# Softmax attention for 5 of 36 tokens per image, gathered by rank and merged with the mixing stage

## The chip, the cores and the metric

One core of one Trainium2 chip runs the whole kernel in one launch. The metric is device time in microseconds (us), the median over runs. Engines are named as in the profile: PE is TensorE's matmul, PEld its weight load, DVE is VectorE, ACT is ScalarE, POOL is GpSimd, SP is SyncE, which issues most DMAs. All data here are 32-bit floats.

## What is computed

The kernel is a vision tower of four layers on 64 images with 36 tokens of 192 features each. The change touches one piece of layer 0, cut from the reference:

```python
scores = jax.nn.sigmoid(jnp.einsum('bld,d->bl', normed, Wr) + br)
k = max(1, int(round(ROUTE_FRAC * l)))            # 0.15 * 36 -> 5
_, idx = jax.lax.top_k(-scores, k)
attn_mask = jnp.zeros((b, l), bool).at[jnp.arange(b)[:, None], idx].set(True)
q = (normed @ Wq + bq).reshape(b, l, H, dh)       # H = 12, dh = 16
kk = (normed @ Wk + bk).reshape(b, l, H, dh)
v = (normed @ Wv + bv).reshape(b, l, H, dh)
logits = jnp.einsum('blhd,bmhd->bhlm', q, kk) / jnp.sqrt(jnp.float32(dh))
probs = jax.nn.softmax(logits, axis=-1)
ctx = jnp.einsum('bhlm,bmhd->blhd', probs, v).reshape(b, l, d)
attn_out = ctx @ Wo + bo
w = scores / (jnp.sum(scores, axis=1, keepdims=True) + 1e-06)
pooled = jnp.einsum('bl,bld->bd', w, normed)
mix_out = (normed + scores[..., None] * pooled[:, None, :]) @ Wm + bm
merged = jnp.where(attn_mask[..., None], attn_out, mix_out)
h = hidden_states + merged
```

The 5 tokens of an image with the lowest scores (ties by position) keep the attention's output, the other 31 keep the mixing output.

## The kernel before

The program is a row of stages, each a block with a barrier at its end, in the list that `program` builds (L3403 to L3414 for the two stages of the change; a layer norm, `norm_block`, stands ahead and another behind). Weights of the next stage are loaded during the stage before it: `load(sp)`, from `loader` (L3517), is the first thing that SP does in each block; it issues up to three zero fills of tables that later layers scatter into (L3521) and then one DMA per weight (L3524).

Activations lie with features on partitions: 192 features are two chunks of P = 96 partitions, all T = 2304 tokens along the free axis. A group is GB = 8 images, N = 288 tokens, and there are 8 groups.

**Mix stage** (`mix_block`, L682). TensorE forms the scores in six groups of 384 tokens, on all 96 partitions alike (L723), and ScalarE takes the sigmoid (L735); both loop over two banks. SP stores one score row to DRAM (L701) and loads it again as 64 images x 36 (L703). VectorE forms the weights w (from L750), compares all pairs of an image's scores (64 x 1296, L760 and L761), GpSimd resolves ties with a multiply (L783) and an add (L785), VectorE pools (L762, L763), sums the ranks (L766), and forms two masks of rank below and above 4.5 (L767, L768). SP stores the masks (L706) and loads them broadcast over partitions and as rows (L710 to L712). VectorE forms normed + scores * pooled (96 x 4608, L771 to L774) and sets the attention's tokens to zero in it (L776).

**Attention stage** (`softmax_attention_block`, L789). It computes attention for all 36 tokens of all images and multiplies the result by a mask. For each group TensorE projects keys and queries (L881), ScalarE adds their bias (L1012, L1021). Then the loop runs over pairs of images, 4 a group, 32 in all. For a pair, GpSimd copies x three times side by side (L841) and spreads the keys over heads with zeros elsewhere (L853); TensorE forms logits of the two images on partitions 0 to 35 and 64 to 99 (L904), values for three heads at once (L917), turns the probabilities (L928), forms the context (L941), turns it back (L952). VectorE subtracts the maximum (L1069, L1073), spreads the values (L1081), divides by the sum (L1092, L1096), adds the bias and masks (L1108). ScalarE takes the exponential (L1034) and copies the turned probabilities (L1028). Per group TensorE adds Wo (L965), Wm (L967) and the two biases (L969, by the two mask rows) in one bank per chunk, and VectorE adds the stage's input x0 (L1115).

The order is written out by hand for each engine, in its function `group`: pair p's turn, then logits of pair p + 2, values of pair p + 1, a projection or an output of a neighbouring group, and the context of pair p. The first and the last group stand outside the loop. TensorE's part:

```python
turn_context(*earlier(i, p)); turn(i, p)
logits(i, parity, p + 2, False)
values(*later(i, p, 1))
if p == 0 and not final: keys(i + 1, first)
if p == 1 and not final: queries(i + 1)
if p >= 2 and not first: out(i - 1, 1 - parity, p - 2, final)
context(i, p)
```

The prediction also names lines of other stages, as they show the length of one operation: L226 is the first matmul of the norm behind the attention, L403 a matmul of the layer's ffn with 64 rows, L1740 and L1751 narrow matmuls of layer 1, L3143 an indirect gather of rows in layer 3.

Of the kernel before, what the change touches and what calls it, by code (L numbers as in the profile page):

```python
# [681 lines left out]
def mix_block(nc, m, w, load, x, mix, work, score, mask, mask_rows, dram_score, dram_mask):  # L682


    few = max(1, int(round(0.15 * L)))
    n = WIDE
    s = carve(m.scratch[:], {"row": (B, (L,), F32), "less": (B, (L, L), F32), "equal": (B, (L, L), F32),
                             "rank": (B, (L,), F32), "low": (B, (2, L), F32), "sum": (P, (B,), F32),
                             "pooled": (P, (2, B), F32)})
    names = ("product", "score", "stored", "rows", "step", "mask", "mask_stored", "mask_loaded", "pooled",  # L690
             "compared", "ranked", "kept_loaded", "equal")
    sems = signals(nc, "mix", *names)
    S = dict(zip(names, sems))
    bl = lambda a: a.rearrange("p (b l) -> p b l", l=L)
    kept = work[:, 0, :]
    with nc.Block() as block:
        @block.sync
        def _(sp):
            load(sp)
            sp.wait_ge(S["score"], T // n + 4)  # L700
            sp.dma_start(dram_score, score[0:1, :]).then_inc(S["stored"], 16)  # L701
            sp.wait_ge(S["stored"], 16)
            sp.dma_start(s["row"], dram_score.rearrange("a (b l) -> (a b) l", l=L)).then_inc(S["rows"], 16)  # L703
# [4 lines left out]
            sp.wait_ge(S["mask_stored"], 32)  # L708
            sp.wait_ge(S["pooled"], 1)
            sp.dma_start(kept, dram_mask[1:2, :].broadcast_to([P, T])).then_inc(S["kept_loaded"], 16)  # L710
            sp.dma_start(mask, dram_mask[0:1, :].broadcast_to([P, T])).then_inc(S["mask_loaded"], 16)
            sp.dma_start(mask_rows, dram_mask).then_inc(S["mask_loaded"], 16)  # L712
            sp.wait_ge(S["mask_loaded"], 32)

        @block.tensor
        def _(pe):
            pe.wait_ge(m.loaded, m.due)
            with pe.Fori(0, T // n // 2) as i:
                for j in range(2):
                    g = 2 * i + j  # L720
                    pe.wait_ge(S["score"], g + 3)
                    for c in range(2):
                        last = nc.tensor.matmul(m.psum[0:P, j, 0:n], w["Wr"][:, c:c + 1].broadcast_to([P, P]),  # L723
                                                x[:, c, span(g, n)], start=c == 0, stop=c == 1)
                    last.then_inc(S["product"], 1)

        @block.scalar
        def _(act):
            act.sem_inc(S["score"], 4)
            act.wait_ge(m.loaded, m.due)  # L730
            with act.Fori(0, T // n // 2) as i:
                for j in range(2):
                    g = 2 * i + j
                    act.wait_ge(S["product"], g + 1)
# [54 lines left out]
def softmax_attention_block(nc, m, w, load, x, x0, mix, mask, mask_rows, dst):  # L789

    H3, PAIRS, V = 3 * L, GB // 2, 3 * DH + 3
# [2873 lines left out]
```

## Time and profile before

| what | value |
|---|---|
| median of 3 runs | 2875.6 us (2873.9 to 2876.13) |
| profiled execution, its own time | 2874.22 us |
| its span in the trace | 2872.4 us |
| mean granted clock of TensorE | 0.889 of full speed |
| busy share of the span | PE 80%, DVE 48%, ACT 38%, POOL 35% |
| PE records, PEld records | 11118, 11118 |

The profile is one execution, taken by the hardware's profiler. A group of instructions is named by its line, engine and operation, with output and input, their shape (partitions x elements) and their count. In a timeline a row gives the start and the busy time; "<-PE psum L904" behind idle time names what ended the wait. PEclk is the clock that TensorE was granted: 1.00 is its full 2.4 GHz, 0.50 is 1.2 GHz. A matmul of 32-bit floats leaves two records, a transpose one.

### The profile page before, as it was taken

Reading aid. Unit: us, or ns where it says so; the run is one execution under the profiler, and the core shown is the slowest. Engines: PE = TensorE matmul, PEld = TensorE weight load, DVE = VectorE, ACT = ScalarE, POOL = GpSimd, SP = SyncE. Lnnn points to the kernel's source line nnn. Section 1 sums busy time; section 2 is a strip of 40 time slices with the busy share of each in tenths; the row PEclk is TensorE's granted clock in tenths of the full one; section 3 lists DMA queues with packets and bytes.
Section 4 is the critical chain, followed back from the end, with each engine's and each line's share of the span. In section 5 each row is a group of like instructions: output and inputs, shape, how many; then the busy total and the mean of one; then the engine's idle time right before and its main releaser. Section 6 shows DMA issues by size and latency. Waiting matters only on the chain. (4 is left out here: it accounts for less than half of the span.)

```text
span 2872.4 us, 40962 instructions
## 1 busy us (share of the span) xinstructions
PE 2310.3 (80%) x11118; PEld 1536.3 (53%) x11118; DVE 1368.5 (48%) x2364; ACT 1099.6 (38%) x2357; POOL 1006.7 (35%) x943
## 2 busy tenths in 40 slices
PE   7876488888799969889785777774699987995895
PEld 5653266544355546654452333333488775884784
DVE  2554643312588732321567999974011115774111
ACT  0235121143666532233466666653123224221332
POOL 0000332210266511000005888864343340554565
PEclk9777697889899989899887999995799997997997
DMA  4001100010000022010000000000455543000675
GB/s 139 11 15 44 38 1 0 1 55 13 34 1 0 0 59 74 8 33 4 10 4 1 0 0 0 0 3 26 138 163 160 159 115 90 10 9 5 175 180 145
DMA packets 85227, 138.08 MB, mean 48 GB/s; under 512 B 31881, under 2 KB 63917, under 8 KB 81730
## 3 DMA queue, kind: packets, MB, share of 16 engines
q1 hardware_dynamic: 64352, 119.74, 13.1%
q0 software_dynamic: 20800, 17.47, 3.9%
q8 instruction: 31, 0.51, 0.1%
q14 instruction: 44, 0.36, 0.0%
HBM read 113.28 MB, written 22.11 MB: 47 GB/s over the span
## 5 line engine op out<-in xcount | busy, mean ns | idle before, releaser
L3298 DVE TENSOR_TENSOR scratch<-scratch,psum 128x512 f32<-128x512 f32 (+1 forms) x116 | 74.0, 638 | 482.5 <-ACT scratch L3276 482.5
L2294 POOL TENSOR_TENSOR scratch<-scratch 128x864 f32<-128x864 f32 x128 | 257.4, 2014 | 30.8 <-DVE scratch L2348 27.9
L2348 DVE TENSOR_TENSOR_SCAN scratch<-psum,scratch 128x864 f32<-128x864 f32 x128 | 250.4, 1956 | 22.0 <-POOL scratch L2274 5.1
L1406 POOL TENSOR_TENSOR scratch<-full,scratch 128x576 f32<-128x576 f32 x96 | 134.8, 1404 | 259.8 <-ACT scratch L1362 236.6
L2247 ACT ACTIVATE psum<-full,rates 128x280 f32 (+1 forms) x384 | 171.2, 489 | 113.0 <-DVE scratch L2348 113.0
L3224 PE MATMUL psum<-scratch,full 128*128 128x256 f32 (+1 forms) x928 | 212.8, 373 | 0.0
L2173 PE MATMUL psum<-scratch,identity 128*128 128x512 f32 (+1 forms) x512 | 208.5, 532 | 0.0
L3224 PEld LDWEIGHTS psum<-scratch,full 128*128 128x128 f32 (+1 forms) x928 | 162.2, 188 | 39.2 <-issue 27.6
L3143 POOL DMA_INDIRECT scratch<-rows,scratch x108 | 102.8, 952 | 213.3 <-PE psum L3206 186.6
L3276 ACT ACTIVATE scratch<-psum 128x512 f32<-128x512 f32 (+1 forms) x116 | 64.8, 558 | 246.2 <-PE psum L3228 246.2
L3239 PE MATMUL psum<-full,scratch 128*128 128x192 f32 (+1 forms) x928 | 154.6, 326 | 0.0
L3161 POOL DMA_INDIRECT sums<-scratch x92 | 139.6, 1517 | 42.4 <-issue 20.4
L1452 DVE TENSOR_TENSOR_SCAN scratch<-psum,scratch 128x288 f32<-128x288 f32 x192 | 134.8, 744 | 35.4 <-ACT psum L1378 27.7
L3239 PEld LDWEIGHTS psum<-full,scratch 128*128 128x128 f32 (+1 forms) x928 | 149.7, 180 | 0.0
L2429 POOL DMA_INDIRECT pairs<-full x108 | 107.7, 997 | 114.3 <-DVE full L2646 84.1
L2473 PE MATMUL psum<-full,weights 96*116 (+1 forms) x576 | 127.6, 383 | 0.0
L2173 PEld LDWEIGHTS psum<-scratch,identity 128*128 128x128 f32 x512 | 89.5, 190 | 67.1 <-issue 61.8
L3228 PE MATMUL psum<-scratch,full 64*128 64x256 f32 (+1 forms) x928 | 122.0, 381 | 0.0
L2287 POOL TENSOR_TENSOR scratch<-full 128x864 f32 (+1 forms) x8 | 16.3, 2036 | 295.5 <-DVEq L2312 295.5
L232 PE MATMUL psum<-scratch,mean_weights 96*96 96x288 f32 x352 | 98.6, 438 | 22.4 <-ACT scratch L249 22.4
L2473 PEld LDWEIGHTS psum<-full,weights 96*116 96x116 f32 x576 | 104.9, 182 | 21.4
L2337 DVE TENSOR_TENSOR scratch<-scratch,psum 128x864 f32<-128x864 f32 (+1 forms) x128 | 112.9, 882 | 6.2 <-ACT scratch L2234 6.2
(468 smaller groups left out, 4664.1 us busy)
## 6 DMA issues: line engine op xcount, KB each, us to landing
full<-a_w SPq DMA_DIRECT2D x24, 1152.0 KB, 5.1
full<-f_Wgu SPq DMA_DIRECT2D x22, 696.0 KB, 6.1
full<-a_w SPq DMA_DIRECT2D x24, 576.0 KB
full<-f_W SPq DMA_DIRECT2D x16, 576.0 KB, 4.1
full<-f_Wdown SPq DMA_DIRECT2D x22, 348.0 KB
sums<-zeros SPq DMA_DIRECT2D x24, 288.0 KB
scratch<-patches SPq DMA_DIRECT2D x8, 864.0 KB, 4.7
full<-sums SPq DMA_DIRECT2D x24, 288.0 KB, 5.9
```

Source lines behind the costliest of these rows:

```text
L1406: nc.gpsimd.tensor_tensor(s[f"b{p % 2}"], delta[:, part(p):part(p) + 1, span(i, N)].broadcast_to([128, 2, N]), s[f"bc{p % AHEAD}"], ALU.mu ...
L1452: nc.vector.tensor_tensor_scan(s[f"h{p % 2}"][:, e, :], a[e], s[f"b{p % 2}"][:, e, :], 0.0, ALU.mult, ALU.add).then_inc(S["scan"], 1)
L2173: last = nc.tensor.matmul(acc[:, lo:hi], m.identity[:], s[f"y{q % YS}"][:, lo:hi], start=False, stop=q == STATES - 1)
L2247: last = nc.scalar.activation(bl(a[q % 2][:, c * N:c * N + N])[:, :, 1:L], bl(dt[:, c, span(i, N)])[:, :, 1:L], ACT.Exp, scale=rates[:, c, ...
L2294: nc.gpsimd.tensor_tensor(s[f"b{q % 2}"], s["dtx"], s[f"bc{q % 2}"].broadcast_to([128, C, N]), ALU.mult).then_inc(S["b"], 1)
L2337: nc.vector.tensor_tensor(by_chunk(s[f"y{q % YS}"])[:, 0:own, :], s[f"h{q % 2}"][:, 0:own, :], m.psum[:, 7:8, 0:N].broadcast_to([128, own, ...
L2348: nc.vector.tensor_tensor_scan(flat(s[f"h{q % 2}"]), a[q % 2], flat(s[f"b{q % 2}"]), 0.0, ALU.mult, ALU.add).then_inc(S["scan"], 1)
L2473: last = nc.tensor.matmul(up(n)[:, b, q * TWO:q * TWO + TWO], each[:, c, k * chunk:k * chunk + chunk], x[:, c, span(i, TWO)], start=c == 0 ...
L3161: nc.gpsimd.indirect_dma_start(out=sums[j], in_=s[f"y{j}"][:, h, :], in_offset=None, compute_op=ALU.add, out_offset=bass.IndirectOffsetOnA ...
L3224: nc.tensor.matmul(out(q, a), wt[:, q, cols(a)], x[:, 0, :], start=a == 0, stop=False)
L3228: last = nc.tensor.matmul(out(q, a), wt[half, 2, cols(a)], x[half, 1, :], start=False, stop=a == 1)
L3239: last = nc.tensor.matmul(m.psum[0:HALF, 6 + j, h * D:h * D + D], s[f"hidden{j}"][:, k, h * HALF:h * HALF + HALF], wb[f"wd{j}"][:, k, :], ...
```

## The change

One stage, `mix_attention_block`, takes the place of both. Queries, logits, softmax, context and Wo are computed for the 5 chosen tokens of each image alone; keys and values are computed for all. To get the chosen tokens, x is turned into rows (TensorE, ScalarE) and stored to DRAM as 2304 x 192 (SP), VectorE finds for each image the token number at each rank from 0 to 4 (`slot`, `first`, `ids`), and GpSimd gathers the rows with five indirect DMAs, one per rank, for 64 images each. They are turned back (`picked`) and projected (`queries`).

Images go in 4 batches of 16. For a batch, logits are 32 matmuls: one image and one chunk of six heads, 30 columns of spread queries as weights against 36 columns of keys, on one of four strips of 32 partitions. The probabilities are turned with four transposes; the context is again 32 matmuls, of 96 columns; `own_heads` keeps each head's own 16 columns, and eight matmuls against a constant (`gather`) sum these to 5 columns per image (`turn_context`). `attended` applies Wo and yields 40 rows for 8 images. `merged` adds, for a group of 8 images, Wm times the masked mixing rows and the product of those 40 rows (and two bias rows) with a selection matrix: row r, column t is 1 where the code of token t (image * 64 + rank) equals the code of row r. The codes go through DRAM, like the masks.

Work within the stage is in straight order on each engine, without loops. The ties' multiply and add go from GpSimd to VectorE, the spreading of keys becomes one of queries. In the loader a weight without a source is memory that isn't loaded ("spare"). The stage takes 18 loaded weights and constants in one, so with one stage less the zero fills of a block move to later blocks. The diff, cut:

```diff
--- before.py
+++ after.py
-def mix_block(nc, m, w, load, x, mix, work, score, mask, mask_rows, dram_score, dram_mask):
...
-def softmax_attention_block(nc, m, w, load, x, x0, mix, mask, mask_rows, dst):
...
+def mix_attention_block(nc, m, w, load, x, x0, mix, work, score, kept, rows, bom, dram_score, dram_mask, dram_code):
...
+    FEW = max(1, int(round(0.15 * L)))
+    BATCHES, QUADS, HELD, R = 4, 2, 4, 32
+    MANY, SLOTS = B // BATCHES, GB * FEW
...
         @block.sync
         def _(sp):
             load(sp)
...
+            sp.wait_ge(S["score"], T // n)
             sp.dma_start(dram_score, score[0:1, :]).then_inc(S["stored"], 16)
...
+            sp.dma_start(s["row"], dram_score.rearrange("a (b l) -> (a b) l", l=L)).then_inc(S["own_scores"], 16)
+            for u in range(RT // 2):
+                sp.wait_ge(S["rows"], u + 1)
+                sp.dma_start(rows[2 * ROWS * u:2 * ROWS * u + 2 * ROWS, :].rearrange("(a p) d -> p a d", p=ROWS),
+                             s[f"rows{u % 4}"]).then_inc(S[f"rows_stored{u % 4}"], 16)
             sp.wait_ge(S["mask"], 1)
             for k in range(2):
                 sp.dma_start(dram_mask[k].rearrange("(b l) -> b l", l=L), s["low"][:, k, :]
                              ).then_inc(S["mask_stored"], 16)
+            sp.dma_start(dram_code[0].rearrange("(b l) -> b l", l=L), s["code"]).then_inc(S["mask_stored"], 16)
+            sp.wait_ge(S["mask_stored"], 48)
             sp.dma_start(kept, dram_mask[1:2, :].broadcast_to([P, T])).then_inc(S["kept_loaded"], 16)
...
+                sp.dma_start(s["sel"][half(hi, SLOTS), :, :], by_half(dram_code)[:, :, hi, :]
+                             .broadcast_to([SLOTS, BATCHES, N])).then_inc(S["code_loaded"], 16)
...
+            pool.wait_ge(m.loaded, m.due)
+            for j in range(4):
+                pool.wait_ge(S[f"rows_stored{j}"], 16 * len(range(j, RT // 2, 4)))
+            pool.wait_ge(S["ids"], 1)
+            for j in range(FEW):
+                nc.gpsimd.indirect_dma_start(
+                    out=s["gathered"][:, j, :], out_offset=None, in_=rows,
+                    in_offset=bass.IndirectOffsetOnAxis(ap=s["ids"][:, j:j + 1], axis=0)).then_inc(S["gathered"], 16)
+            pool.wait_ge(S["pads"], 1)
...
+                    pool.wait_ge(S["logits"], b - 1)
...
+                    pool.wait_ge(S["q_out"], c + 1)
...
+                    nc.gpsimd.tensor_tensor(
+                        s[f"qa{b % 2}"][:, c, :, 0:6 * FEW].rearrange("p b (h j) -> p b h j", h=6),
+                        q.broadcast_to([P, MANY, 6, FEW]), head.broadcast_to([P, MANY, 6, FEW]), ALU.mult
+                        ).then_inc(S["apart"], 1)
...
+            def token_rows():
+                for u in range(RT // 2):
+                    if u >= 2:
+                        pe.wait_ge(S["rows"], u - 1)
+                    for a in range(2):
+                        at = ROWS * (2 * u + a)
+                        for c in range(2):
+                            last = nc.tensor.transpose(m.psum[:, 2 + u % 2, a * D + c * P:a * D + c * P + P],
+                                                       x[:, c, at:at + ROWS], m.identity[0:P, 0:P])
+                    last.then_inc(S["turned"], 1)
+
+            def values():
+                for b in range(BATCHES):
+                    for p in range(0, GB, 2):
+                        u = (GB * b + p) // 2
+                        if u >= 2:
+                            pe.wait_ge(S["v_out"], u - 1)
+                        for a in range(2):
+                            for c in range(2):
+                                for hi in range(2):
+                                    last = nc.tensor.matmul(m.psum[half(hi, L), 4 + u % 2, a * D:a * D + D],
+                                                            x[:, c, tokens(MANY * b + GB * hi + p + a)], w["Wv"][:, c, :],
+                                                            start=c == 0, stop=c == 1)
+                        last.then_inc(S["v"], 1)
...
+            def picked():
+                pe.wait_ge(S["rows"], RT // 2)
+                pe.wait_ge(S["gathered"], 16 * FEW)
+                for c in range(2):
+                    for j in range(FEW):
+                        last = nc.tensor.transpose(m.psum[0:P, 2 + c, B * j:B * j + B],
+                                                   s["gathered"][:, j, c * P:c * P + P], m.identity[0:B, 0:B])
...
+            def logits(b):
+                pe.wait_ge(S["q_out"], 2)
+                pe.wait_ge(S["apart"], 2 * b + 2)
+                pe.wait_ge(S["k_out"], 4 * b + 4)
+                if b >= 2:
+                    pe.wait_ge(S["sub"], b - 1)
+                for q in range(QUADS):
+                    for c in range(2):
+                        for hi in range(2):
+                            for r in range(HELD):
+                                i = image(0, hi, q, r)
+                                last = nc.tensor.matmul(logit_at(b, q, c, hi)[R * r:R * r + R, :],
+                                                        s[f"qa{b % 2}"][:, c, i, :], work[:, c, tokens(MANY * b + i)],
+                                                        start=True, stop=True)
+                last.then_inc(S["logits"], 1)
...
+            def context(b):
+                pe.wait_ge(S["prob_out"], b + 1)
+                if b:
+                    pe.wait_ge(S["own"], b)
+                else:
+                    pe.wait_ge(S["v_out"], BATCHES * GB // 2)
+                for q in range(QUADS):
+                    for c in range(2):
+                        for r in range(HELD):
+                            for hi in range(2):
+                                at = combo(q, c)
+                                last = nc.tensor.matmul(
+                                    m.psum[R * r:R * r + R, CTX + hi, at * P:at * P + P],
+                                    s["turned"][half(hi, L), at, R * r:R * r + R],
+                                    s["v"][half(hi, L), b, HELD * q + r, c * P:c * P + P], start=True, stop=True)
+                last.then_inc(S["ctx"], 1)
...
+            def merged(g):
+                b, hi = divmod(g, 2)
+                if g:
+                    pe.wait_ge(S["out"], g)
...
+                pe.wait_ge(S["attended_out"], b + 1)
+                held = half(hi, SLOTS + 2)
+                for c in range(2):
+                    last = nc.tensor.matmul(m.psum[0:P, WIDE_BANK + c, 0:N], s[f"ao{b % 2}"][held, c * P:c * P + P],
+                                            s["sel"][held, b, :], start=False, stop=True)
+                last.then_inc(S["merged"], 1)
+
+            scores()
+            token_rows()
+            values()
+            picked()
+            keys(0)
+            queries()
+            for g in range(1, 5):
+                keys(g)
+            logits(0)
+            keys(5)
+            logits(1)
+            turn(0)
+            keys(6)
+            context(0)
+            keys(7)
+            turn_context(0)
+            logits(2)
+            turn(1)
+            attended(0)
+            context(1)
+            merged(0)
+            turn_context(1)
+            merged(1)
+            logits(3)
+            turn(2)
+            attended(1)
+            context(2)
+            merged(2)
+            turn_context(2)
+            merged(3)
+            turn(3)
+            attended(2)
+            context(3)
+            merged(4)
+            turn_context(3)
+            merged(5)
+            attended(3)
+            merged(6)
+            merged(7)
...
+            def token_rows():
+                for u in range(RT // 2):
+                    act.wait_ge(S["turned"], u + 1)
+                    if u >= 4:
+                        act.wait_ge(S[f"rows_stored{u % 4}"], 16 * (u // 4))
+                    nc.scalar.activation(s[f"rows{u % 4}"].rearrange("p a d -> p (a d)"), m.psum[:, 2 + u % 2, 0:2 * D],
+                                         ACT.Copy).then_inc(S["rows"], 1)
...
+            def turned(b):
+                if b:
+                    act.wait_ge(S["ctx"], b)
+                else:
+                    for j in range(2, 4):
+                        act.wait_ge(S[f"rows_stored{j}"], 16 * len(range(j, RT // 2, 4)))
+                act.wait_ge(S["prob_turned"], b + 1)
+                nc.scalar.activation(s["turned"][0:100, :, :].rearrange("p a r -> p (a r)"), m.psum[0:100, TURN, 0:512],
+                                     ACT.Copy).then_inc(S["prob_out"], 1)
...
+            scores()
+            token_rows()
+            values()
+            picked()
+            act.wait_ge(S["pooled"], 1)
+            keys(0)
+            act.wait_ge(S["bq"], 1)
+            queries()
+            nc.scalar.preload_act_table_set(EXP)
+            for g in range(1, 5):
+                keys(g)
+            exponential(0)
+            keys(5)
+            turned(0)
+            exponential(1)
+            keys(6)
+            keys(7)
+            turned(1)
+            context(0)
+            exponential(2)
+            attended(0)
+            turned(2)
+            context(1)
+            exponential(3)
+            attended(1)
+            turned(3)
+            context(2)
+            attended(2)
+            context(3)
+            attended(3)
...
+            def rank():
+
+                si = s["row"].rearrange("p (a l) -> p l a", a=1).broadcast_to([B, L, L])
+                sj = s["row"].rearrange("p (a l) -> p a l", a=1).broadcast_to([B, L, L])
+                dve.wait_ge(S["own_scores"], 16)
+                nc.vector.tensor_tensor(s["less"], sj, si, ALU.is_lt)
+                step(nc.vector.tensor_tensor(s["equal"], sj, si, ALU.is_equal))
...
+                step(nc.vector.tensor_reduce(s["rank"], s["less"], AXX, ALU.add))
...
+                step(nc.vector.tensor_reduce(s["first"], s["slot"], AXX, ALU.add))
+                nc.vector.tensor_copy(s["ids"], s["first"]).then_inc(S["ids"], 1)
...
+                nc.vector.tensor_scalar(s["code"], s["rank"], w["image"], None, ALU.add).then_inc(S["mask"], 1)
...
+            def top(b):
+
+                logit = m.psum[:, b % 2, 0:8 * L].rearrange("p (a l) -> p a l", l=L)
+                dve.wait_ge(S["logits"], b + 1)
+                nc.vector.tensor_reduce(s[f"top{b % 2}"], logit, AXX, ALU.max).then_inc(S["top"], 1)
+                if b >= 2:
+                    dve.wait_ge(S["prob_turned"], b - 1)
+                dve.wait_ge(S["top"], b + 1)
+                nc.vector.tensor_tensor(s[f"prob{b % 2}"][:, :, 0:L], logit, s[f"top{b % 2}"]
+                                        .rearrange("p (a l) -> p a l", l=1).broadcast_to([128, 8, L]),
+                                        ALU.subtract).then_inc(S["sub"], 1)
...
+            dve.wait_ge(S["score"], T // n)
+            weigh()
+            rank()
+            for j in range(2):
+                nc.vector.memset(s[f"qa{j}"][:, :, :, 6 * FEW:R], 0.0)
+            last = nc.vector.memset(s["prob0"], 0.0)
+            last.then_inc(S["pads"], 1)
+            pool_tokens()
+            mixing()
+            for j in range(2, 4):
+                dve.wait_ge(S[f"rows_stored{j}"], 16 * len(range(j, RT // 2, 4)))
+            nc.vector.memset(s["prob1"], 0.0).then_inc(S["pads"], 1)
+            dve.wait_ge(S["pads"], 2)
+            select()
+            top(0)
+            keep()
+            normalize(0)
+            top(1)
+            normalize(1)
+            own_heads(0)
+            top(2)
+            normalize(2)
+            own_heads(1)
+            add(0)
+            add(1)
+            top(3)
+            normalize(3)
+            own_heads(2)
+            add(2)
+            add(3)
+            own_heads(3)
+            for g in range(4, GROUPS):
+                add(g)
...
+               **{k: (P, (2, D), F32, a[f + k]) for k in ("Wq", "Wk", "Wv", "Wo", "Wm")},
                **{k: (P, (2,), F32, a[f + k]) for k in ("bq", "bk", "bv")},
+               "head": (P, (6,), F32, a["c_head"]), "own": (128, (P,), F32, a["c_own"]),
+               "gather": (128, (4 * few,), F32, a["c_gather"]), "slot_code": (128, (1,), F32, a["c_slot_code"]),
+               "image": (B, (1,), F32, a["c_image"]), "place": (B, (few,), F32, a["c_place"].broadcast_to([B, few])),
+               "token": (B, (L,), F32, a["c_token"]), "spare": (128, (1056,), F32, None)},
...
-                        sp.dma_start(placed[k][name], source).then_inc(m.arrived[k % 2], 16)
+                        if source is not None:
+                            sp.dma_start(placed[k][name], source).then_inc(m.arrived[k % 2], 16)
...
-            dues[k % 2] += 16 * len(weights)
+            dues[k % 2] += 16 * len([name for name, spec in weights.items() if spec[3] is not None])
```

## Rows read from the trace of the kernel before

**Rows 1.** Windows: us, busy (x instructions) by engine, granted clock, DMA share, GB/s.
```profile
271.92:323.84 51.92, 11.21 (x24) 4.91 (x24) 35.26 (x15) 7.10 (x9) 10.40 (x2) 0.60 0.24 67
...
334.00:406.00 72.00, 62.51 (x528) 43.35 (x528) 34.82 (x85) 18.60 (x37) 30.86 (x50) 1.00 0.01 1
406.00:580.80 174.80, 156.51 (x964) 101.90 (x964) 62.20 (x157) 28.42 (x56) 41.85 (x70) 0.77 0.00 0
...
273.40:279.50 6.10, 6.05 (x10) 2.79 (x11) 0.00 (x0) 2.35 (x3) 0.00 (x0) 0.50 0.81 267
...
289.80:334.00 44.20, 7.69 (x16) 4.16 (x16) 33.59 (x18) 2.78 (x4) 15.22 (x10) 0.50 0.22 61
```

**Rows 2.** Timeline, one pair: start, us, engine, line, out<-in, count [idle <-releaser].
```profile
348.93 0.43 PEld L941 LDWEIGHTS psum<-scratch 108*36 108x36 f32 x16 [0.41 <-issue]
...
350.87 0.93 PE L904 MATMUL psum<-scratch 96*36 96x216 f32 x8
...
351.73 1.55 PE L917 MATMUL psum<-weights,scratch 96*108 96x192 f32 x8
```

**Rows 3.** Timeline where the mix stage begins, TensorE, ScalarE and SyncE.
```profile
273.45 8.39 PE L723 MATMUL psum<-full,weights 96*96 x16 [9.57 <-ACTq L729]
...
276.44 1.28 ACT L735 ACT_TABLE_LOAD   x1 [4.52 <-PE psum L723]
...
277.73 0.58 ACT L735 ACTIVATE full<-psum,weights 96x384 f32 x1
...
286.71 0.23 SPq L701 DMA_DIRECT2D score_rows<-full  x1
...
288.10 0.50 SPq L703 DMA_DIRECT2D scratch<-score_rows  x1
```

**Rows 4.** Timeline where the attention stage ends and the next begins.
```profile
580.34 0.45 DVE L1115 TENSOR_TENSOR full<-psum,full 96x288 f32<-96x288 f32 x1 [4.83 <-PE psum L969]
...
581.94 1.27 PE L226 MATMUL psum<-full,mean_weights 96*96 x2 [1.64 <-PEq L60]
```

**Rows 5.** DMA issues (count, KB, us to landing), then a timeline of GpSimd.
```profile
scratch<-rows,scratch POOLq DMA_INDIRECT x108, 3.9
...
mask_dram<-scratch SPq DMA_DIRECT2D x2, 9.0 KB, 1.8
...
2030.45 0.95 POOL L3143 DMA_INDIRECT scratch<-rows,scratch  x1 [0.30 <-issue]
```

**Rows 6.** Timeline of TensorE: projections at the start and later.
```profile
325.72 4.12 PE L881 MATMUL psum<-full,weights 96*96 96x288 f32 x8 [40.21 <-DVE scratch L1060]
...
340.68 2.10 PE L881 MATMUL psum<-full,weights 96*96 96x288 f32 x8
```

**Rows 7.** Groups by line, both stages: count | busy, mean ns | idle before.
```profile
L783 POOL TENSOR_TENSOR scratch<-scratch,weights 64x1296 f32<-64x1296 f32 x1 | 7.5, 7492 | 145.5 <-DVE scratch L761 145.5
...
L776 DVE TENSOR_TENSOR full<-full 96x4608 f32<-96x4608 f32 x1 | 5.0, 4953 | 0.0
...
L785 POOL TENSOR_TENSOR scratch<-scratch 64x1296 f32<-64x1296 f32 x1 | 2.9, 2907 | 0.1
...
L760 DVE TENSOR_TENSOR scratch<-scratch 64x1296 f32<-64x1296 f32 x1 | 1.5, 1501 | 0.0
```

**Rows 8.** Timeline of TensorE in two later stages with narrow matmuls.
```profile
660.92 0.92 PE L403 MATMUL psum<-full,weights 64*128 64x384 f32 x4
...
1195.62 1.20 PE L1740 MATMUL psum<-scratch 96*72 96x72 f32 x16
1196.65 2.88 PE L1751 MATMUL psum<-scratch 72*96 72x72 f32 x32
```

**Rows 9.** DMA queues, 323.84 to 406 us: packets, MB, share.
```profile
q8 instruction: 5, 0.08, 0.4%
```

**Rows 10.** Groups of TensorE's matmuls by line, both stages.
```profile
L917 PE MATMUL psum<-weights,scratch 96*108 96x192 f32 x256 | 60.3, 388 | 0.0
...
L941 PE MATMUL psum<-scratch 108*36 108x51 f32 x512 | 19.1, 219 | 0.0
```

More of the change, by code:

```diff
@@ L717, in _, with scores @@
             pe.wait_ge(m.loaded, m.due)
[L718 to L721, printed above, removed]
+            def scores():
+                for g in range(T // n):
+                    if g >= 2:
+                        pe.wait_ge(S["score"], g - 1)
                     for c in range(2):
-                        last = nc.tensor.matmul(m.psum[0:P, j, 0:n], w["Wr"][:, c:c + 1].broadcast_to([P, P]),
+                        last = nc.tensor.matmul(m.psum[0:P, g % 2, 0:n], w["Wr"][:, c:c + 1].broadcast_to([P, P]),
@@ new lines, in turn_context @@
+            def turn_context(b):
+                pe.wait_ge(S["own"], b + 1)
+                if b:
+                    pe.wait_ge(S["attended_out"], b)
+                else:
+                    pe.wait_ge(S["v_out"], BATCHES * GB // 2)
+                for hi in range(2):
+                    for q in range(QUADS):
+                        for c in range(2):
+                            at = c * 2 * SLOTS + hi * SLOTS + q * HELD * FEW
+                            last = nc.tensor.matmul(m.psum[0:P, SMALL, at:at + HELD * FEW], s["own"][:, hi, combo(q, c), :],
+                                                    w["gather"], start=True, stop=True)
+                last.then_inc(S["ctx_turned"], 1)
@@ new lines, in attended @@
+            def attended(b):
+                pe.wait_ge(S["ctx_out"], 2 * b + 2)
+                for k in range(2):
+                    for hi in range(2):
+                        last = nc.tensor.matmul(m.psum[half(hi, SLOTS), SMALL, 256:256 + D],
+                                                s[f"ctx{b % 2}"][:, k, hi * SLOTS:hi * SLOTS + SLOTS], w["Wo"][:, k, :],
+                                                start=k == 0, stop=k == 1)
+                last.then_inc(S["attended"], 1)
@@ new lines, in weigh @@
+            def weigh():
+                step(nc.vector.tensor_reduce(s["sum"], bl(score), AXX, ALU.add))
+                step(nc.vector.tensor_scalar(s["sum"], s["sum"], 1e-6, None, ALU.add))
+                step(nc.vector.reciprocal(s["sum"], s["sum"]))
+                step(nc.vector.tensor_tensor(bl(mix[:, 0, :]), bl(score),
+                                             s["sum"].rearrange("p (b a) -> p b a", a=1).broadcast_to([P, B, L]),
+                                             ALU.mult))
@@ L1135, in _ @@
-            for p in range(2):
-                top(0, p, True)
-            values(0, 0, True)
-            groups(dve, group)
-            context(GROUPS - 1, 1, PAIRS - 1, False)
-            for c in range(2):
-                add(GROUPS - 1, c)
+            dve.wait_ge(S["score"], T // n)
+            weigh()
+            rank()
+            for j in range(2):
+                nc.vector.memset(s[f"qa{j}"][:, :, :, 6 * FEW:R], 0.0)
+            last = nc.vector.memset(s["prob0"], 0.0)
+            last.then_inc(S["pads"], 1)
```

549 lines of the change are left out of this document (193 added, 356 removed).

## The prediction

> **What bounds it now.** I first cut the trace at the two stages that the change replaces, in the view by windows [rows 1]. The mix stage runs from 271.92 to 323.84 us: VectorE is busy for 35.26 of 51.92 us and TensorE for 11.21, so VectorE's long passes are its chain. The attention stage runs to 580.8: in its two longest stretches TensorE is busy for 62.51 of 72.00 and 156.51 of 174.80 us, with no other engine over half, so TensorE and the short waits between its steps bound it. A matmul of 32-bit floats leaves two records, each with a weight load; the stage has some 1,500 of them. The timeline of one pair of images [rows 2] shows the loop: logits (L904), values (L917), transposes, context (L941), each a short burst that waits for another engine in between. The pair takes about 6.2 us and there are 32. The timeline of the start and end [rows 3, 4] gives the borders: TensorE begins at 273.45, the last addition ends at 580.34 + 0.45 = 580.79, and the next stage's matmuls start 1.15 us later.
>
> The profiled execution took 2874.2 us (span 2872.4 and 1.8 around it), 1.4 below the median of 2875.6. The sum is made against 2874.2.
>
> **The change, part by part.** I count TensorE's records in the new code: 24 for scores, 36 for turning x into rows, 256 for values, 64 for keys, 8 for queries, 26 other transposes, 256 for logits, 256 for context, 64 to gather the context, 32 for Wo and 96 for the merged output, 1,118 against some 1,530 before in both stages. What changes more is their length and the waits: logits stream 36 columns instead of 216, and all images of a batch of 16 go in one burst. So I walk TensorE's chain from 273.45.
>
> *Scores.* Before, ten records run at half clock until 279.5 [rows 1] and three table loads of 1.28 us hold ScalarE up [rows 3]. After, one load lies ahead and TensorE runs two groups ahead. 10 records by 0.61 us, then 14 by half of that, is 284.0; with its tail and the last activation (0.58) scores end at 285.0 instead of 286.7.
>
> *Rows.* ScalarE copies 9 units of 128x384, 0.58 each as its 96x384 of L735 [rows 3]. The fifth waits for the first store on SP, which is behind the score row's store and load: 1.4 us between these two issues [rows 3] and 0.5 for the second, so 286.9. I take 2.7 us to land, between 1.8 for 9 KB and the 3.9 of an indirect transfer [rows 5], so 289.6. Three more units, and values start near 291.6.
>
> *Values.* 256 records of 192 columns. Two images go to partitions 0 and 64. In L904, built alike, 8 records of 216 columns take 0.93 us [rows 2], of which some 0.2 is the last one's tail: 0.09 each, though one alone needs 0.17 by the rate of L917 (8 of 192 columns in 1.55). So two run side by side: 0.08 each, 20.5 us. The bounds are 0.08 and 0.155. After a pause the clock stays low: it was half until 334.0 although TensorE restarted at 325.72 [rows 1, 6]. The same 8.3 us at half speed adds 4.2. Values end at 316.5. Before, this time was VectorE's and TensorE was idle.
>
> *What lies beside it.* VectorE starts to weigh at 285.1 (6 us as now), ranks for 9.6 (five passes of 1.50 [rows 7], then small ones; the multiply and add come from GpSimd, which had taken 7.49 and 2.91), has the row numbers at 300, ends pooling at 311.4 and mixing at 321.6. Five gathers on GpSimd, 1.25 us apart, land 3.9 after the last issue [rows 5]: 309. All of it is covered by the values until 316.5; if the values were faster, the gather (309) and pooling (311.4) would be next. Ids, masks, codes and their reloads (SP) are needed after 325. 15 more weight loads move to SP in the norm stage before, at some 0.45 us each; nothing else is on SP there. The zero fills of one stage move to later stages: no cost.
>
> *Queries and first keys.* 10 transposes 1.2, keys(0) 2.1, queries 2.3: TensorE is at 322.1. Two activations and the exponential's table load (1.28) make ScalarE free at 324.0. Keys wait for their two banks, so 2.1 + 0.6 each: keys(4) leaves TensorE at 332.6. The wait for the gather stands ahead of all keys and logits; that is why it matters.
>
> *Logits.* 64 records of 36 columns a batch. L941 has 16 weight loads of 36 columns in 0.43 us [rows 2], 0.027 each; L1740, without column tiles, has 16 records in 1.20 [rows 8], 0.075. These are the bounds; I take 0.03, near L941, which is tiled as the new ones are. Logits(0) 1.9, keys(5) 2.1, logits(1) 1.9: 338.5. VectorE meanwhile does top(0) from 334.5 and then the 4.95 us keep (two operands of 96x4608, as L776 [rows 7]); normalize(0) is queued behind it and ends at 341.6, so TensorE waits 3.1 for it. Turn and keys(6): 344.4.
>
> *The rest.* Four contexts of 64 records by 0.03 (1.9 each; 0.08 a record if 96 columns went one by one, but L403 shows that row halves overlap: 4 records of 384 columns in 0.92 [rows 8]) 7.7; four gathers of the context, 16 records by 0.09 as in L1751 (32 in 2.88), 5.8; keys(7) 1.9; two logits 3.8; three turns 1.2; four Wo 3.0; eight outputs of 12 records by 0.24, 23.0; waits 7.2 (three of 1.4 where attended() waits for ScalarE, which sits in turned() first, and 3.0 for the last addition and the block's end). For the 26 steps, eight of them in two parts, I add 0.2 at each of 34 changes, 6.8. Together 60.4: 404.8.
>
> *Clock.* From 334.0 to 580.8 the granted clock averaged (72 x 1.00 + 174.8 x 0.77) / 246.8 = 0.84 [rows 1]. Of the 88 us after 316.5 some 66 go with TensorE's clock (the rest are the waits and changes above); at 0.84 they become 79, 13 more. The end is 418 instead of 580.8: **163 us less, 2711 us**. With the full clock throughout it is 2698.
>
> **A rule against the gather.** GpSimd took 7.49 us for a pass while VectorE ran passes over SBUF beside it, and 2.91 for one of equal size that was mostly alone [rows 7]; VectorE runs such passes through the gather. If GpSimd lost as much there, five issues would take up to 16 us instead of 6, the gather would land near 319 and the chain would be 3 us longer: 2714. The worst is that it waits for mixing to end (321.6) and lands at 328: 2723. The Trainium skill, SBUF — State Buffer, section "Who interferes with whom", says that a VectorE instruction with two SBUF inputs blocks only a GpSimd instruction that reads SBUF, and that writing descriptors is held up by copies and tensor_scalar in their two-port modes. By that rule the pooling passes delay nothing and the sum stands.
>
> **Rivals.**
> *A, low clock.* Bursts of narrow matmuls with waits leave the clock at 1.2 GHz for the whole stage. For it: 0.77 in the second stretch [rows 1]; against: 72 us at 1.00 in the same loop. Values 16 us more, the 66 us doubled instead of 79: 2711 + 16 + 53 = 2780.
> *B, narrow records at 0.075 us.* The trace has no narrow burst over 16 records, and a long one could be held by issue. 512 x 0.045 / 0.84 = 27: 2738.
> *C, code.* Loops become straight code, a weight load and a matmul for each of 1,118 records. A code packet is 0.08 MB / 5 = 16 KB, and five came in 82 us [rows 9]; at that rate nine come in 146, closer together in the bursts. If each one stopped TensorE for a small transfer's 1.8 us: 16 us, 2727. Against: no gap in the old loop stands at a fetch. The Trainium skill, Advanced Engine Details and Errata, section "ISA Cache", names lines of 256 instructions and few of them, by which a burst of 64 records (128 instructions) crosses a line every second time; that gives C's count of nine.
> *D, slower.* In logits, context, its gather and values the 832 records do not overlap at all (a strip of columns is loaded again only when its matmul has ended). Then each lasts as long as one alone: 388 ns for values as in L917, 219 for the others as in L941 [rows 10]: 256 x 0.308 + 512 x 0.189 + 64 x 0.129 = 184, 2895. It decides from 163 / 832 = 0.20 us more per record than I take. Against it: 0.93 us for the eight records of L904 and 0.43 for the 16 weight loads of L941, which lasts 219 ns each and so overlaps.
>
> **How the numbers follow.** Forecast with its own spread (full clock 2698 to late gather 2723, values at 0.155 2730, some more for the landing of rows): 0.64. A 0.13, B 0.12, C 0.07, D 0.04. The forecast is the likeliest case, 2711. The range goes from full clock with records of 0.023 and changes of 0.1 (2698 - 4 - 3) at 2690 to past A at 2785, which takes in B, C and values at 0.155 with B; it leaves out D, mixtures of A and B, and tails of the forecast, under 2 in 10. A measurement of this kernel tells about 0.2% (5.8 us) from no change; only D and a mixture of A with a part of D reach there: faster 0.95, same 0.01, slower 0.04.
>
> **What would show it.** One stage of about 146 us where two took 309. Scores ending near 285; first values near 292 and the last near 316, 16 records a unit in 1.3 us at full clock; the transposes of picked rows not waiting for the gather; logits and context at 1.9 us per 64 records (B: 4.8; D: 14); the granted clock between 0.8 and 1 from 300 on (A: 0.5); table loads one for the sigmoid and one for the exponential. I am wrong if TensorE idles for over 10 us between values and the end, if VectorE's passes rather than TensorE set the time at which logits(0) starts, or if the stages after the next norm change by more than 5 us.

## The result, and the profile after

The changed kernel takes 2728.16 us (median of 4 runs, 2725.97 to 2729.03) against 2874.75 before: ratio 0.9482, 95% interval 0.9466 to 0.9498. The profiled execution took 2728.09, its span is 2726.3. Forecast were 2711 and a range of 2690 to 2785.

The windows over the new stage, with the columns of [rows 1]:

```profile
272.50:292.00 19.50, 15.95 (x60) 9.12 (x60) 7.70 (x7) 8.31 (x15) 0.00 (x0) 0.76 0.32 109
...
295.50:315.00 19.50, 19.50 (x237) 13.74 (x234) 19.17 (x16) 6.86 (x14) 9.53 (x5) 0.99 0.32 81
315.00:338.90 23.90, 16.99 (x195) 10.61 (x196) 15.93 (x12) 9.70 (x18) 14.03 (x7) 0.96 0.00 1
338.90:412.00 73.10, 69.59 (x572) 43.36 (x572) 13.49 (x24) 9.12 (x25) 2.31 (x2) 0.50 0.00 1
412.00:425.30 13.30, 11.55 (x38) 5.52 (x36) 2.26 (x3) 0.65 (x2) 0.00 (x0) 0.76 0.00 0
```

The fourth row is the one to see: for 73 us TensorE is busy all but 3.5 us, at a granted clock of 0.50. The fall comes in the stretch just before, in which TensorE has no record:

```profile
334.00:337.00 3.00, 0.00 (x0) 0.00 (x0) 3.00 (x1) 0.00 (x0) 3.00 (x1) 1.00 0.00 0
337.00:338.80 1.80, 0.00 (x0) 0.00 (x0) 1.73 (x5) 0.00 (x0) 1.80 (x2) 0.51 0.00 0
```

TensorE's own timeline shows what it waits for there:

```profile
272.52 11.16 PE L785 MATMUL psum<-full,weights 96*96 96x384 f32 x24 [9.18 <-PEq L60]
...
289.73 2.38 PE L796 MATMUL psum<-identity,full 96*128 96x96 f32 x12 [2.94 <-ACT scratch L986]
292.04 22.95 PE L809 MATMUL psum<-weights,full 96*36 96x192 f32 x256
314.93 0.76 PE L828 MATMUL psum<-identity,full 64*96 64x64 f32 x10
...
330.41 0.77 PE L852 MATMUL psum<-full,scratch 96*32 96x36 f32 x64
331.11 2.18 PE L819 MATMUL psum<-full,weights 96*96 96x288 f32 x8
333.22 0.77 PE L852 MATMUL psum<-full,scratch 96*32 96x36 f32 x64
338.86 1.09 PE L865 MATMUL psum<-identity,scratch 128*100 128x128 f32 x4 [4.87 <-DVE scratch L1165]
339.74 4.05 PE L819 MATMUL psum<-full,weights 96*96 96x288 f32 x8
...
355.08 1.51 PE L904 MATMUL psum<-weights,coef 96*40 96x192 f32 x8 [1.17 <-ACT coef L1035]
...
418.52 3.78 PE L921 MATMUL psum<-full,weights 96*96 96x288 f32 x8 [0.85 <-DVE full L1179]
...
426.60 7.07 PE L226 MATMUL psum<-full,mean_weights 96*96 x16 [2.13 <-PEq L60]
```

Ahead of turn(0) (L865) TensorE waits 4.87 us for VectorE's normalize(0) (L1165). The same projection, eight records of L819, takes 2.18 us before that wait and 4.05 behind it. VectorE's timeline gives the reason for the wait, and GpSimd's the one for a late gather:

```profile
300.06 4.89 DVE L1120 TENSOR_TENSOR full<-full 96x4608 f32<-96x4608 f32 x1
304.98 4.95 DVE L1121 TENSOR_REDUCE scratch<-full 96x128 f32<-96x4608 f32 x1
309.96 5.14 DVE L1127 TENSOR_TENSOR full<-full,scratch 96x2304 f32<-96x2304 f32 x2
...
331.22 0.46 DVE L1149 TENSOR_REDUCE full<-psum 128x8 f32<-128x288 f32 x1 [7.59 <-PE psum L852]
331.71 0.46 DVE L1153 TENSOR_TENSOR scratch<-psum,full 128x288 f32<-128x288 f32 x1
332.08 5.27 DVE L1134 TENSOR_TENSOR full<-full 96x4608 f32<-96x4608 f32 x1
...
424.50 0.75 DVE L1179 TENSOR_TENSOR full<-psum,full 96x576 f32<-96x576 f32 x1 [6.04 <-PE psum L926]
```

```profile
300.07 5.87 POOL L759 DMA_INDIRECT full<-token_rows,scratch  x1 [150.68 <-DVE scratch L1105]
306.24 0.94 POOL L759 DMA_INDIRECT full<-token_rows,scratch  x1 [0.31 <-issue]
...
309.91 0.91 POOL L759 DMA_INDIRECT full<-token_rows,scratch  x1 [0.30 <-issue]
```

keep() (L1134, 5.27 us) stands between top(0) and normalize(0), while VectorE had been idle for 7.59 us just before. The last addition ends at 424.50 + 0.75 = 425.25, against 580.79 [rows 4]: 155.5 us earlier. The spans differ by 146.1 only. Of the 9.4 us given back 6.6 lie in one later stage, the first projection of layer 1; the other 2.8 (0.6 ahead of it, 2.2 behind) were not followed further. That stage before (first row) and after:

```profile
719.10:759.20 40.10, 28.63 (x72) 12.29 (x72) 19.62 (x34) 28.58 (x52) 0.00 (x0) 0.85 0.17 60
```

```profile
564.20:610.90 46.70, 35.21 (x72) 14.36 (x72) 19.63 (x34) 28.52 (x52) 0.00 (x0) 0.74 0.18 66
```

The same 72 records, the other engines as busy as before, but a clock of 0.74 in place of 0.85.

### The profile page after: what moved, and what is told of

Read it like the earlier page. It is cut to its first block and busy times, and to the rows that moved or that the text cites. A ratio compares the mean times of both kernels' runs of the same rounds, so it can differ in the third digit from the quotient of the medians.

```text
span 2726.3 us, 39098 instructions
## 1 busy us (share of the span) xinstructions
PE 2216.0 (81%) x10708; PEld 1468.3 (54%) x10708; DVE 1295.8 (48%) x2165; ACT 1074.7 (39%) x2327; POOL 944.8 (35%) x826
## 5 line engine op out<-in xcount | busy, mean ns | idle before, releaser
L1527 DVE TENSOR_TENSOR_SCAN scratch<-psum,scratch 128x288 f32<-128x288 f32 x192 | 134.8, 744 | 35.4 <-ACT psum L1453 27.7
```

The source lines that it names most:

```text
L1527: nc.vector.tensor_tensor_scan(s[f"h{p % 2}"][:, e, :], a[e], s[f"b{p % 2}"][:, e, :], 0.0, ALU.mult, ALU.add).then_inc(S["scan"], 1)
```

## The experiments

Stage is the time from the first instruction of the new stage to the first of the next; "falls" is when the granted clock first falls after the values; layer 1 is the projection named above. These three come from the one execution that was profiled, time is the median. All are us.

| run | stage | falls | layer 1 | time |
|---|---|---|---|---|
| the change | 153.8 | 337, in the wait | 46.7 | 2728.2 |
| e1_keep_early | 143.0 | 345 | 40.1 | 2716.3 |
| e2_filler | 128.5 | 379 | 40.1 | 2703.7 |
| e3_context_first | 150.2 | 338, in the wait | 46.7 | 2727.9 |
| e4_one_strip | 166.1 | 341, again 365 | 40.1 | 2738.1 |
| e5_keep_context | 113.6 | 377 | 40.1 | 2681.9 |
| e6_keep_context_rows | 112.7 | 380 | 46.7 | 2688.2 |
| e7_filler_context | 139.4 | 356 | 40.1 | 2711.5 |
| e8_halves | 154.0 | 339, in the wait | 46.7 | 2732.4 |
| e9_shift_short | 128.6 | 362 | 40.1 | 2697.6 |
| e10_shift_long | 115.7 | 381 | 46.2 | 2695.7 |
| e11_change_shift | 155.6 | 339, in the wait | 40.1 | 2723.2 |

e8 to e11 were timed once. Executions of one kernel can differ by more than many of the effects below: those of e2 took 2701.0, 2701.9, 2705.5 and 2718.5, those of e6 2682.4 to 2690.7. The kernel before took 2879.5 us beside e1 to e4 (ratios 0.9433, 0.9404, 0.9472, 0.9504) and 2875.6 beside e5 to e8 (0.9324, 0.9343, 0.9431 for e5 to e7).

**The wait before turn(0).** Take it away:

```diff
             select()
-            top(0)
             keep()
+            top(0)
             normalize(0)
```

> VectorE's pass keep() (5.27 us) is moved ahead of top(0), into the 7.6 us in which VectorE is idle from 323.6 to 331.2. Theory G (the wait of 4.87 us before turn(0) lets the clock fall, and it then stays low): the wait goes, 4.9 us, and the stretch from 339 to 412, 73 us at half clock, runs mostly at the full one, some 30 us more: 2693 us (2688 to 2705). Rival N (the clock falls because of the narrow bursts and transposes themselves, whatever the wait): the wait alone goes, 2723 us, and the granted clock from turn(0) on stays at 0.5. Rival V (another wait takes its place, as ScalarE's exponential or the next pass is late): 2726 to 2728.

Or fill it:

```diff
             logits(1)
+            for _ in range(10):
+                nc.tensor.matmul(m.psum[0:P, SMALL, 0:N], w["Wk"][:, 0, 0:P], x[:, 0, span(0, N)], start=True, stop=True)
             turn(0)
```

> Ten matmuls of 288 columns whose result nobody reads (20 records, 5.3 us at full clock) are put into TensorE's wait of 4.87 us between logits(1) and turn(0). Nothing else changes. Theory G (idle TensorE lets the clock fall): some 0.4 us more work on the chain, and the stretch after it at the full clock, 32 us less: 2697 us (2690 to 2708). Rival N (the narrow bursts make it fall): 0.4 us longer, 2728 to 2729 us, with 0.5 from turn(0) on as now.

Filled, the stage is 25.3 us shorter although TensorE does 5 us more. From turn(0) on, in windows of the run with the filler:

```profile
339.70:378.90 39.20, 35.69 (x566) 24.23 (x565) 13.53 (x24) 8.55 (x23) 2.39 (x2) 1.00 0.01 2
378.90:401.80 22.90, 20.25 (x46) 9.69 (x45) 2.26 (x3) 1.19 (x4) 0.00 (x0) 0.50 0.00 0
```

566 records at 1.00 where the change had 0.50: that is theory G's result for this wait, and not the 0.5 from turn(0) on of rival N. The three waits of 1.17 us lie in this stretch too, and the clock stayed. With the wait taken away instead, 10.8 us are gained, more than the wait, but the clock fell at 345, 0.3 us after the first wait of 1.17 us, so G's 2693 was missed: the wait is not the only place where it can fall.

**The waits before attended().** ScalarE's order, three times:

```diff
-            turned(1)
             context(0)
+            turned(1)
```

> In ScalarE's order context(0), (1), (2) stand ahead of turned(1), (2), (3). The three waits of 1.17 us before attended() should go: 3 x 1.17 = 3.5 us, 2724.6 us. Theory G: the clock is as now, since the wait before turn(0) is as now. Rival N' (the small waits keep the low clock low): the clock rises between 355 and 412 and the time falls by 10 us or more. Rival V: turned() is then late in place of context() and nothing is gained, 2728.

The stage is 3.6 us shorter, as 3 x 1.17 says, and the clock is as it was. In the time this is 0.1%, inside the interval (0.9456 to 0.9489). Both edits together:

> keep() ahead of top(0) and context() ahead of turned() together. In the run with keep() alone the clock fell at 345, right after the wait of 1.17 us before attended(0). Theory G (waits of TensorE let the clock fall, this one too): with no wait from 331 to the last additions the clock stays at 1.0 and the stage ends some 33 us earlier than with keep() alone (the steps from turn(0) on took 39.2 us at full clock in the run with the filler, less 3 x 1.17, and 12 for the last three): 2684 us (2680 to 2695). Rival N (the narrow bursts make it fall): it falls near 345 again and only the waits go: 2712 us.

2681.9 us, as G gave. TensorE from turn(0) to the last addition but one, and then:

```profile
332.70:376.60 43.90, 42.95 (x596) 28.17 (x596) 14.89 (x27) 9.85 (x27) 2.52 (x2) 1.00 0.01 2
376.60:384.80 8.20, 6.32 (x12) 3.04 (x12) 0.75 (x1) 0.01 (x1) 0.00 (x0) 0.50 0.00 0
```

This version beats both kernels: 1.7% below the change, 6.8% below the kernel before. The filler with the new order of ScalarE should then have done as well:

> The filler of 20 records before turn(0), and context() ahead of turned(). Theory G: the clock, which stayed full until 379 with the filler alone, stays full to the last additions: 2703.7 - 3.5 - 10 = 2690 us. Rival N: it falls near 375 again and only the waits go, 2700 us.

It did not: the clock fell at 355.7, with TensorE busy without a gap from turn(0) on.

```profile
340.50:356.00 15.50, 15.50 (x273) 11.20 (x273) 6.51 (x13) 5.42 (x14) 2.37 (x2) 0.99 0.01 3
356.00:413.40 57.40, 54.70 (x338) 29.95 (x336) 9.21 (x14) 4.57 (x14) 0.01 (x1) 0.53 0.00 1
```

So from turn(0) on e5 and e7 give TensorE the same instructions without a wait, and lose the clock 44 and 15 us later. To see whether the offset alone can do that, two or six matmuls that nobody reads were put ahead of the scores, in e5 and in the change:

```diff
+            for _ in range(2):
+                nc.tensor.matmul(m.psum[0:P, WIDE_BANK, 0:N], w["Wk"][:, 0, 0:P], x[:, 0, span(0, N)], start=True, stop=True)
             scores()
```

> As the version with keep() and context() early (2682 us), but two matmuls of 288 columns that nobody reads stand ahead of the scores (4 records, some 2.1 us at half clock); from there on TensorE's row of instructions is the same, later. Theory Q (the row of instructions with its waits decides where the clock falls): it falls at the last additions again, 377 + 2, and the time is 2684 us. Theory O (the offset of that row counts too, as between the two runs with one and with no filler): the clock may fall anywhere after turn(0), and the time with it, up to 2715 us; the layer-1 projection may take 46.5 instead of 39.8 us for the same reason.

> The same with six such matmuls (12 records, some 6 us, the first part at half clock). Theory Q: it falls at the last additions again, near 383, and the time is 2682 + 5 to 6 = 2688 us. Theory O: anywhere, 2688 to 2720 us.

> The changed kernel itself with the two matmuls ahead of the scores. Theory W (the wait of 4.87 us before turn(0) lets the clock fall): it falls in that wait again, as in every run that has the wait, and 70 us or more at half clock follow: 2730 us. Theory O alone (only the offset): the fall may come elsewhere, and the time drops to 2700 us or so.

Theory Q fell: with the short shift the clock went at 362 and the stage took 15 us more than e5's, with the long one it stayed until the last additions (381). The short one, up to the fall:

```profile
335.90:362.30 26.40, 26.38 (x452) 18.42 (x453) 10.87 (x21) 7.43 (x20) 2.38 (x2) 1.00 0.01 2
```

In the change with the shift it fell in the wait again, as in all four runs that have 4.87 us there (the change, e3, e8, e11); e11's time is 5 us lower than the change's as its layer-1 projection was short. In e4 the wait is 3.70 us, and the clock fell 0.2 us behind it. The seven runs without a wait of this length all reached turn(0) at full clock. So this wait costs the clock; but without it the clock can still be lost later. The falls without a wait (e2, e4's second, e7, e9) all come within 1 us of the end of turn_context's 16 narrow matmuls (L896), in the projection behind them; in e7 the clock fell at 355.7:

```profile
353.63 1.53 PE L896 MATMUL psum<-weights,scratch 128*96 128x20 f32 x16
355.01 3.49 PE L921 MATMUL psum<-full,weights 96*96 96x288 f32 x8
```

In e5, e6 and e10 the same step ran four times at full clock, so N in a weaker form (narrow steps let the clock fall at some starts) is left open. The layer-1 projection took either 40.1 or 46.2 to 46.7 us over all runs, with the zero fills at the same place in each, so the fills are not what lengthens it; in it too the clock is what differs (0.85 or 0.86 over the short form, 0.69 to 0.74 over the long).

**Side by side, or one by one.** Loops of logits and context with the strip r outermost:

```diff
-                for q in range(QUADS):
-                    for c in range(2):
-                        for hi in range(2):
-                            for r in range(HELD):
+                for r in range(HELD):
+                    for q in range(QUADS):
+                        for c in range(2):
+                            for hi in range(2):
```

> Logits and context with the strip of 32 columns as the outermost loop, so that 8 matmuls in a row hit one strip (and for the context one half of the rows) instead of another strip each time. The work is the same. Theory S (records overlap because neighbours sit on other strips): a record alone at 1.01 ns a column (192 columns in 0.194) takes 0.037 us for logits and 0.097 for context, twice that at half clock: 2 x 1.6 + 2 x 3.5 for logits and 4 x 10.9 for context, 54 us: 2782 us (2760 to 2790). Rival I (0.012 us a record is the issue alone and strips do not matter): 2728 us. Rival D of the prediction (each record waits for the one before to end) would show 219 ns a record in these bursts: 512 x 0.2, over 2810 us.

In its timeline (logits, then context, at full clock):

```profile
331.50 1.96 PE L852 MATMUL psum<-full,scratch 96*32 96x36 f32 x64
...
345.36 3.37 PE L880 MATMUL psum<-scratch,weights 36*32 36x96 f32 x64
```

The burst of logits takes 1.96 us instead of 0.77: records do overlap when neighbours sit on other strips, and theory S has the right sign. (For the context the edit also keeps to one half of the rows, so its 3.37 against 1.00 us is not the strips' alone.) Its size was too large (3.37 us for the context, not the 6.2 that 0.097 a record gives), and rival D's 219 ns are far off. The Trainium skill, TensorEngine Tiling (Array Packing), section "Key Properties", says that different tiles load weights and multiply in parallel; the two lengths of the logits agree, 0.012 against 0.031 us a record. The stage took 12.3 us more; the time rose by less than S gave (ratio 0.9504 against 0.9482), with the clock back at 1.00 from 345 to 365 and the layer-1 projection in its short form.

**The gather.** The first pooling pass in two halves:

```diff
-                step(nc.vector.tensor_tensor(work, x, mix[:, 0:1, :].broadcast_to([P, 2, T]), ALU.mult))
+                for c in range(2):
+                    step(nc.vector.tensor_tensor(work[:, c, :], x[:, c, :], mix[:, 0, :], ALU.mult))
```

> VectorE's first pooling pass over 96 x 4608 with two inputs (4.89 us from 300.06) is cut into two of 96 x 2304. Its product is the same. Theory W (GpSimd's first gather issue, 5.87 us instead of 0.95, waited for the VectorE pass that ran): the first issue takes 2.5 + 0.95 = 3.4 us, and the second is held by the second half, or not held at all if only the start of an issue waits. Rival F (the first issue of a stage is slow by itself): 5.9 us again, whatever VectorE does. The time is as before the edit, 2728 us, in both, as the gather is hidden behind the values.

```profile
302.11 3.47 POOL L759 DMA_INDIRECT full<-token_rows,scratch  x1 [153.09 <-DVE scratch L1105]
305.88 2.10 POOL L759 DMA_INDIRECT full<-token_rows,scratch  x1 [0.30 <-issue]
308.29 0.91 POOL L759 DMA_INDIRECT full<-token_rows,scratch  x1 [0.30 <-issue]
```

Theory W: the first issue waits for the half that runs (3.47, not 5.87) and the second for the other half (2.10); the pass that follows, a reduction with one input, holds none. In the change's rows the fifth issue began at 309.91, 0.05 us ahead of the next two-input pass (L1127), and took 0.91: there a pass that started later did not hold it.

**Row stores.** SyncE stores units 0 and 1 ahead of the score row's load:

```diff
             sp.dma_start(dram_score, score[0:1, :]).then_inc(S["stored"], 16)
+            store_rows(0)
+            store_rows(1)
             sp.wait_ge(S["stored"], 16)
```

> As the one before, and SyncE issues the first two stores of token rows ahead of the load of the score row instead of behind it. The first store goes from 286.3 to some 284.9, ScalarE's fifth copy and so the values start 1.4 us earlier; the wait before the last rows falls from 2.9 to 1.5 us. If nothing else is late the end is 1.4 us earlier than without it; rival: the last gather lands near 313.5, so that picked() waits for it and nothing of the 1.4 us is left.

The stage is 0.9 us shorter than e5's, of the 1.4 expected; the time is longer, as the layer-1 projection was in its long form (46.7) where it was profiled.

## Why the prediction was right, and where it missed

**Up to turn(0) the walk held.** Scores end at 284.3 (forecast 285.0), values run from 292.04 to 314.99 (291.6 to 316.5), logits(0) starts at 330.41 (332.6), turn(0) at 338.86 (341.6). Values take 0.090 us a record with 3.9 us of them at half clock, near the 0.08 taken. The wait for VectorE behind keep() was foreseen, as 3.1 us; it was 4.87, because logits(1) ended sooner.

**The narrow records were over-priced.** 64 logits take 0.77 us, 0.012 each, below the lower bound of 0.027. That bound was read from L941 [rows 2], whose 36-column weights go by turns to two halves of the columns; it was no floor for four strips by turns. On one strip a logits record takes 0.031 (e4), near the 0.03 that I had taken. Of the 0.2 us per change of step nothing is seen either. The steps from turn(0) on need 51.0 us in e5 (332.78 to 383.75), with the last 7 at half clock; the forecast had 404.8 - 341.6 = 63.2, of which 4.2 are three waits that e5 does not have.

**The clock step failed.** "At 0.84 they become 79, 13 more": the mean of the old stage was carried over. Here the clock was 0.50 from 338.9 to 412, and the steps from turn(0) on took 86.4 us, 35.4 more than in e5, of which 3.5 are the waits before attended(). That is rival A's state, for a part of the stage. It does not follow from the bursts as such, since 566 records of them ran at 1.00 in e2; it began in the wait that I had put into the sum at its length alone. How much of the 35.4 us the wait alone costs depends on the run: with it taken away or filled the stage was 10.8 (e1) to 25.3 us (e2) shorter, and with the three small waits gone too 14.4 (e7) to 40.2 (e5).

**The balance.** Stage end 418 forecast, 425.25 measured: 2.7 earlier at turn(0), of which 0.9 is an earlier start (272.52, not 273.45); 12.2 us less in e5's steps; 35.4 more clock and waits in place of 13. Then 9.4 us lost behind the stage, 6.6 of them in layer 1, where I had said that over 5 us would prove me wrong. TensorE's waits between the values and the end sum to 11.3 us (0.87, two of 0.59, 4.87, three of 1.17, 0.85), over the 10 that I had named too. So the 17 us between forecast and result are the clock's, in the stage and behind it, less what the narrow records gave. Without the over-priced records it would be near 30: that the two errors had opposite signs is luck.

**Rivals.** B and D fall with 0.012 us a record. C falls: 256 records of the values follow each other in 22.95 us without a gap. The rule on GpSimd: I took it that the pooling passes delay nothing; the first issue was held for 4.9 us. It cost nothing, as the last issue ended at 310.8 and picked() started at 314.93 without a wait. The Trainium skill, SBUF — State Buffer, section "Who interferes with whom", reports tensor_tensor passes that did not stall DMA issued by GpSimd; here e8 shows that one with two SBUF inputs does, from the issue's start to the pass's end, while a reduction does not, as that section says. Whether the issue is held because it reads its row numbers from SBUF was not tested.

## What to carry to other kernels

A wait of TensorE can cost more than its length: price it by what the steps behind it take at half clock, and look for work that can stand in it, or for a pass that can leave it (here one line of VectorE's order was worth 11 us of the stage, and with three of ScalarE's 40, or 27 with the same start shifted: e9 against e11). When an edit moves the start of long stages, compare the granted clock of the later stages before looking for a cause in their work. Small matmuls that follow each other on different column strips cost a fraction of what a row of them on one strip does.

## What the runs showed of the hardware that was not expected

The same row of TensorE's instructions, without a wait, kept the full clock for 44 us (e5) or lost it after 15 (e7) or 26 us (e9), depending on when it started; what decides, beside waits, stays open. Likewise the layer-1 projection has two lengths, 40 and 46 us, with the same instructions. An indirect issue of GpSimd takes 0.91 us, or that and what is left of the two-input pass that VectorE is running when it starts (5.87, 3.47 and 2.10 us).
